# Expert weights loaded behind the first keys of the attention layer ahead of each mixture

**Trace summary.** The page is one execution under the profiler, slowest core; times in us unless marked ns, Lnnn a source line. Parts: engine busy times, 40 slices in busy tenths (PEclk is TensorE's granted clock), DMA queues, the critical chain, the costliest instruction groups (busy, mean ns, idle before and its releaser), DMA issues. The chain is left out here.

```text
span 1874.2 us, 31849 instructions
## 1 busy us (share of the span) xinstructions
PE 1203.5 (64%) x8231; PEld 874.7 (47%) x8233; DVE 1036.5 (55%) x2504; ACT 672.6 (36%) x1337; POOL 631.5 (34%) x800
## 2 busy tenths in 40 slices
PE   3885258997148759335888765688852468898700
PEld 1554235675135424135666543466642335777500
DVE  4774252333669755963566534466736654555443
ACT  2773003332148746460455511255520012333300
POOL 3662004221747501200344310244400004555375
PEclk9997558999569979668899966699965578999955
DMA  3110522221211000001000001100017102444533
GB/s 96 38 34 23 213 84 65 65 64 41 82 38 39 21 1 0 0 1 34 12 12 14 3 10 30 35 12 11 8 36 304 66 17 67 130 122 120 105 101 118
DMA packets 79191, 106.52 MB, mean 57 GB/s; under 512 B 15011, under 2 KB 66060, under 8 KB 77708
## 3 DMA queue, kind: packets, MB, share of 16 engines
q1 hardware_dynamic: 61244, 45.58, 7.8%
q0 software_dynamic: 11136, 30.42, 6.4%
q10 hardware_dynamic: 6736, 29.62, 4.0%
HBM read 81.46 MB, written 24.12 MB: 56 GB/s over the span
## 5 line engine op out<-in xcount | busy, mean ns | idle before, releaser
L342 POOL TENSOR_TENSOR a_t<-a_t,a_mx 128x512 f32<-128x512 f32 x256 | 264.9, 1050 | 139.1 <-DVE a_mx L360 130.9
L354 DVE TENSOR_TENSOR a_t<-a_ps,a_bias 128x512 f32<-128x512 f32 x256 | 171.8, 682 | 43.8 <-PE a_ps L504 43.2
L1395 PE MATMUL f_re_ps<-f_w_in,f_re_xT 128*128 x544 | 188.4, 471 | 0.0
L443 ACT ACTIVATE a_pT<-a_ps 128x512 f32<-128x512 f32 x256 | 151.7, 593 | 81.4 <-PE a_ps L515 81.0
L360 DVE TENSOR_REDUCE a_mx<-a_t 128x4 f32<-128x512 f32 x256 | 167.5, 675 | 0.0
L451 ACT ACTIVATE a_p<-a_t 128x512 f32<-128x512 f32 x256 | 160.9, 628 | 12.1 <-POOL a_t L342 11.7
L515 PE MATMUL a_ps<-ident,a_p 128*128 128x128 f32 x1024 | 153.1, 283 | 0.0
L1283 POOL DMA_INDIRECT f_re_xg<-f_rows_in,f_re_index x136 | 131.4, 966 | 55.6 <-issue 55.0
L526 PE MATMUL a_ps<-a_pT,a_vx 128*32 128x128 f32 x2048 | 108.3, 285 | 50.9 <-DVE a_o_n L382 33.9
L1404 PE MATMUL f_re_ps<-f_w_out,f_re_hT 128*128 x512 | 135.4, 385 | 0.0
L1329 DVE TENSOR_TENSOR f_re_hin<-f_re_ps,f_bias 128x256 f32<-128x256 f32 (+1 forms) x136 | 68.4, 503 | 117.5 <-PE f_re_ps L1395 113.5
(11 more groups left out here) (292 smaller groups left out, 2306.2 us busy)
## 6 DMA issues: line engine op xcount, KB each, us to landing
f_rows_out<-f_re_y SPq DMA_DIRECT2D x136, 128.0 KB, 1.7
f_w_out<-in_L_w ACTq DMA_DIRECT2D x16, 512.0 KB, 15.9
f_w_in<-in_L_w ACTq DMA_DIRECT2D x8, 1024.0 KB, 21.7
a_kM<-in_ctxT SPq DMA_DIRECT2D x256, 16.0 KB, 1.6
a_vraw<-in_ctx SPq DMA_DIRECT2D x32, 128.0 KB, 2.1
f_rows_in<-f_np_xn SPq DMA_DIRECT2D x16, 256.0 KB, 2.2
f_w_in<-in_L_w ACTq DMA_DIRECT2D x8, 512.0 KB, 14.1
a_cT<-in_ctxT SPq DMA_DIRECT2D x64, 64.0 KB, 1.8
```

Source lines behind the costliest of these rows:

```text
L342: nc.gpsimd.tensor_tensor(tc_, tc_, mx[:, c, :].unsqueeze(2).to_broadcast([P, T4, P]), ALU.subtract)\
L354: nc.vector.tensor_tensor(t_sb[:, c, :].rearrange("p (t s) -> p t s", t=T4), ps_s[:, c, :].rearrange("p (t s) -> p t s", t=T4), b.unsqueez ...
L443: nc.scalar.activation(pT[:, c % 2, :, :], ps_t[c % 2].rearrange("p (t s) -> p t s", t=T4), ACT.Copy)\
L1395: last = nc.tensor.matmul(PS[:, 2 + u, 0:FG], xT[:, u, d, :], w_in[:, one(expert(1)), d, :].rearrange("p o n -> p (o n)"), start=(d == 0), ...
```

**Starting point.**

| | before |
|---|---|
| median of 3 runs | 1876.26 us |
| profiled execution, its own time | 1875.89 us |
| its span in the trace | 1874.2 us |
| granted TensorE clock, mean over the span | 0.808 |
| PE busy | 1203.5 us (64%) |
| VectorE busy | 1036.5 us (55%) |
| ScalarE busy | 672.6 us (36%) |
| GpSimd busy | 631.5 us (34%) |
| DMA, mean | 57 GB/s, 106.52 MB |
| expert loads, median us from issue to landing | w_in 14.1 (0.5 MB), 21.7 (1 MB); w_out 15.9 (0.5 MB) |

**Task.**

```python
x = x + _L0_xattn_ref(ctx_1024, ctx_1024, _layernorm(x), mask_Bx1xSxS2_ik1, W_out, b_out)
x = x + _L0_ffn_ref(_layernorm(x), router_w, w1, b1, w2, b2)     # 8 experts, hidden 512, top 2, gelu
x = x + _L1_xattn_ref(...); x = x + _L1_ffn_ref(...)             # attention, quantized gated FFN
x = x + _L2_xattn_ref(...); x = x + _L2_ffn_ref(...)             # attention, LoRA mixture
x = x + _L3_xattn_ref(_layernorm(x), ctx_1024, ctx_1024, mask_Bx1x1xS2_ik0, Wq, bq, Wk, bk, Wv, bv, Wo, bo)
x = x + _L3_ffn_ref(_layernorm(x), gw, gb, w1, b1, w3, b3, w2, b2, ...)  # 32 experts, hidden 128, top 4 of 4 groups, silu gate, shared expert

# one mixture (layer 0)
logits = jnp.einsum('th,eh->te', x, router_w)
topk_logits, topk_idx = jax.lax.top_k(logits, K)
probs = jax.nn.softmax(topk_logits, axis=-1)
combine = zeros.at[jnp.arange(T)[:, None], topk_idx].add(probs)
hmid = jax.nn.gelu(jnp.einsum('th,efh->etf', x, w1) + b1[:, None, :], approximate=False)
y = jnp.einsum('etf,ehf->eth', hmid, w2) + b2[:, None, :]
out = jnp.einsum('eth,te->th', y, combine)
```

**Patch.** The buffers of the expert weights are allocated before the attention layer, and its SyncE queue issues all 16 loads directly behind the keys of batches 0 and 1 and ahead of those of batch 2. The bias is issued by ScalarE in the statistics stage of the mixture, and layer 1's three matrices by SyncE at the start of the routed stage, ahead of its stores. The routed stage waits for the bias (VectorE) and the weights (TensorE) on semaphores of their own.

```diff
@@ -167,12 +167,15 @@
...
             def _(act):
+                if bias_load is not None:
+                    bias_sb, bias, bias_in = bias_load
+                    act.dma_start(bias_sb[:, :, :].rearrange("p e f -> p (e f)"), bias.partition_broadcast(P)).then_inc(bias_in, 16)
                 act.wait_ge(var_ready, 1)
...
 def attention(nc, layer, X, ident, below, parity, ctx, ctxT, scale, mask_kind, mask=None, wq=None, bq=None, wk=None,
-              bk=None, wv=None, bv=None, wo=None, bo=None):
+              bk=None, wv=None, bv=None, wo=None, bo=None, experts_ahead=None):
 
...
@@ -314,8 +317,17 @@
...
                         sp.dma_start(vraw[:, w, :], ctx[one(k), :, :].rearrange("o s d -> (o s) d")).then_inc(ctx_in[w], 16)
+
+                def load_experts(j):
+                    if experts_ahead is not None:
+                        w_in_sb, w_in, w_out_sb, w_out, group, weights_in = experts_ahead
+                        e = bass.ds(group * j, group)
+                        sp.dma_start(w_in_sb[:, e, :, :], w_in[:, e, :, :]).then_inc(weights_in, 16)
+                        sp.dma_start(w_out_sb[:, e, :, :], w_out[:, e, :, :]).then_inc(weights_in, 16)
                 load(0, 0)
                 load(1, 1)
+                for j in range(8):
+                    load_experts(j)
                 with sp.Fori(1, B // 2) as j:
...
@@ -843,8 +855,6 @@
...
                 nc.scalar.activation(e[:, :], gap[:, :], ACT.Exp).then_inc(e_ready, 1)
-                for dst, src in background:
-                    act.dma_start(dst, src).then_inc(arrived, 16)
 
...
@@ -1290,6 +1298,9 @@
...
             def _(sp):
+                for dst, src in after:
+                    sp.dma_start(dst, src).then_inc(later_in, 16)
+
                 def store(k, r):
...
@@ -1367,7 +1380,7 @@
...
             def _(pe):
-                pe.wait_ge(arrived, 16 * loads)
+                pe.wait_ge(weights_in, 16 * B)
 
...
@@ -1491,24 +1504,19 @@
...
         m = Pool(nc, stack, layer)
-        arrived = m.sem("arrived")
-        w_in_sb, bias_sb, w_out_sb = m.sb("w_in", [P, E, KD, FG]), m.sb("bias", [P, E, FG]), m.sb("w_out", [P, E, FT, D])
+        bias_in, later_in = m.sem("bias_in"), m.sem("later_in")
+        bias_sb = m.sb("bias", [P, E, FG])
         combine = m.sb("combine", [P, B, E + shared])
...
         b2_sb = m.sb("b2", [rows, D])
-        GROUP = E // 8
-        background = [(bias_sb[:, :, :].rearrange("p e f -> p (e f)"), bias.partition_broadcast(P))]
-        for g in range(0, E, GROUP):
-            background.append((w_in_sb[:, g:g + GROUP, :, :], w_in[:, g:g + GROUP, :, :]))
-            background.append((w_out_sb[:, g:g + GROUP, :, :], w_out[:, g:g + GROUP, :, :]))
-        rounding = None
+        rounding, after = None, []
         if later is not None:
...
             for k in range(3):
-                background.append((wn[k][:, :].rearrange("p (t n) -> p t n", t=wide // P if k < 2 else KD), sources[k].rearrange("(t p) n -> p t n", p=P)))
+                after.append((wn[k][:, :].rearrange("p (t n) -> p t n", t=wide // P if k < 2 else KD), sources[k].rearrange("(t p) n -> p t n", p=P)))
             rounding = (wn, wT, ident, wide)
...
@@ -1520,17 +1528,17 @@
...
                 loads.append((rb[:, :], router_bias.partition_broadcast(P)))
-            norm_statistics(nc, layer, X, mean, rstd, 1.0, loads)
+            norm_statistics(nc, layer, X, mean, rstd, 1.0, loads, bias_load=(bias_sb, bias, bias_in))
             norm_and_product(nc, layer, X, ident, mean, rstd, rw, logits, XT=XT, small_bias=rb, rows_out=rows_in)
             if gated:
-                route_grouped(nc, layer, logits, combine, chosen, share, E, 8, 4, K, background, arrived)
+                route_grouped(nc, layer, logits, combine, chosen, share, E, 8, 4, K)
             else:
-                route_top2(nc, layer, logits, combine, chosen, share, E, background, arrived)
+                route_top2(nc, layer, logits, combine, chosen, share, E)
             add_product(nc, layer, X, ident, combine, b2_sb, rows)
...
                 experts(nc, layer, X, XT, combine[:, :, E:], shared_blob, shared, F, gated)
-        routed_experts(nc, layer, rows_in, rows_out, gathered[4:], token, tile_expert, w_in_sb, bias_sb, w_out_sb, arrived, len(background),
+        routed_experts(nc, layer, rows_in, rows_out, gathered[4:], token, tile_expert, w_in_sb, bias_sb, w_out_sb, bias_in, weights_in, after, later_in,
                        ident, E, F, gated, TILES)
...
@@ -1923,6 +1931,13 @@
...
 
+def expert_weights(nc, stack, layer, E, n_in, n_out):
+
+    w_in = stack.enter_context(nc.sbuf_tensor(f"{layer}_w_in", [P, E, KD, n_in // KD], F32))
+    w_out = stack.enter_context(nc.sbuf_tensor(f"{layer}_w_out", [P, E, n_out // D, D], F32))
+    return w_in, w_out
+
+
 def program(nc, a, out):
...
@@ -1932,22 +1947,29 @@
...
         gathered = [[stack.enter_context(nc.semaphore(f"{layer}_gathered{k}")) for k in range(12)] for layer in ("f0", "f3")]
+        w12_in, w13_in = [stack.enter_context(nc.semaphore(f"{layer}_weights_in")) for layer in ("f0", "f3")]
         wide = stack.enter_context(ExitStack())
...
         ctx, ctxT = a["ctx"], a["ctxT"]
-        attention(nc, "a0", X, ident, below, parity, ctx, ctxT, 1 / 16, "int_qk", a["mask_qk"], wo=a["L0_woT"], bo=a["L0_bo"])
-        mixture(nc, "f0", X, ident, below, gathered[0], a["L0_router"], None, a["L0_b2"], (a["L0_w1"], a["L0_b1"], a["L0_w2"]), None, 8, 512, 2, False,
+        f0_weights = stack.enter_context(ExitStack())
+        w1_sb, w2_sb = expert_weights(nc, f0_weights, "f0", 8, KD * 512, 4 * D)
+        attention(nc, "a0", X, ident, below, parity, ctx, ctxT, 1 / 16, "int_qk", a["mask_qk"], wo=a["L0_woT"], bo=a["L0_bo"],
+                  experts_ahead=(w1_sb, a["L0_w1"], w2_sb, a["L0_w2"], 1, w12_in))
+        mixture(nc, "f0", X, ident, below, gathered[0], a["L0_router"], None, a["L0_b2"], (w1_sb, a["L0_b1"], w2_sb, w12_in), None, 8, 512, 2, False,
                 later=(wT, (a["L1_gate"], a["L1_up"], a["L1_down"]), 768))
+        f0_weights.close()
         attention(nc, "a1", X, ident, below, parity, ctx, ctxT, 1 / 4, "inverted", (a["mask_bool"], a["mask_boolT"]))
...
         lora(nc, "f2", X, ident, (a["L2_router"], a["L2_loraA"]), a["L2_router_b"], a["L2_base"], a["L2_base_b"], a["L2_loraB"], 8, 8, 2.0)
+        w13_sb, w3o_sb = expert_weights(nc, stack, "f3", 32, KD * 256, D)
         attention(nc, "a3", X, ident, below, parity, ctx, ctxT, 1 / 4, "int_k", a["mask_k"], wq=a["L3_wq"], bq=a["L3_bq_heads"], wk=a["L3_wk"],
-                  bk=a["L3_bk_heads"], wv=a["L3_wv"], bv=a["L3_bv"], wo=a["L3_wo"], bo=a["L3_bo"])
-        mixture(nc, "f3", X, ident, below, gathered[1], a["L3_gw"], a["L3_gb"], a["L3_b2"], (a["L3_w13"], a["L3_b13"], a["L3_w2"]), a["L3_shared"],
+                  bk=a["L3_bk_heads"], wv=a["L3_wv"], bv=a["L3_bv"], wo=a["L3_wo"], bo=a["L3_bo"],
+                  experts_ahead=(w13_sb, a["L3_w13"], w3o_sb, a["L3_w2"], 4, w13_in))
+        mixture(nc, "f3", X, ident, below, gathered[1], a["L3_gw"], a["L3_gb"], a["L3_b2"], (w13_sb, a["L3_b13"], w3o_sb, w13_in), a["L3_shared"],
                 32, 128, 4, True)
```

More of the change, by code:

```diff
@@ L110, in _, with norm_statistics @@
                 pool.wait_ge(made, 2)
-def norm_statistics(nc, layer, X, mean, rstd, scale, loads, zeros=(), ones=()):
+def norm_statistics(nc, layer, X, mean, rstd, scale, loads, zeros=(), ones=(), bias_load=None):
     with ExitStack() as stack:
@@ L824, in top_picks, with route_top2 @@
     c.do(nc.vector.tensor_copy(index_f[:, :, :], index8[:, :, :]))
-def route_top2(nc, layer, logits, combine, chosen, share, E, background, arrived):
+def route_top2(nc, layer, logits, combine, chosen, share, E):
     with ExitStack() as stack:
@@ L872, in softmax_rows, with route_grouped @@
     c.do(nc.vector.tensor_tensor(scores, scores, spread(top, N), ALU.mult))
-def route_grouped(nc, layer, logits, combine, chosen, share, E, GROUPS, TOP_GROUPS, TOP, background, arrived):
+def route_grouped(nc, layer, logits, combine, chosen, share, E, GROUPS, TOP_GROUPS, TOP):
     G = E // GROUPS
@@ L1210, in _, with routed_experts @@
                 run(B - 1, 1, False, True)
-def routed_experts(nc, layer, rows_in, rows_out, gathered, token, tile_expert, w_in, bias, w_out, arrived, loads, ident, E, F, gated, TILES):
+def routed_experts(nc, layer, rows_in, rows_out, gathered, token, tile_expert, w_in, bias, w_out, bias_in, weights_in, after, later_in, ident, E, F, gated, TILES):
     FT, FG = F // P, F * (2 if gated else 1)
@@ L1302, in _ @@
                     sp.wait_ge(stored[r], 16 * (TILES // NG))
+                if after:
+                    sp.wait_ge(later_in, 16 * len(after))
             @block.vector
             def _(dve):
-                dve.wait_ge(arrived, 16 * loads)
+                dve.wait_ge(bias_in, 16)
                 def take_index(k, r):
@@ L1482, in mixture @@
```

(2 more changed lines are left out.)

**Outcome.** Run time went up by 0.91%.

The changed kernel takes 1894.22 us (median of 4 runs, 1890.81 to 1897.3) beside 1876.28 us (4 runs, 1876.09 to 1876.88): ratio 1.0091, 95% interval 1.0072 to 1.0111. The profiled execution took 1897.3 us, the longest of the four; its span is 1895.6 us, its mean granted clock 0.802.

The account below looks back on a forecast made before the run. ScalarE's issuing of expert loads was taken to bound the first mixture's routing stage, and attention's batches to follow without slack. Sum: 1876.3 - 23.0 + 14 + 12 + 1.5 = about 1881 us, range 1869 to 1891; slower 0.55.

Parts of the forecast that it names:

- the stalls: Attention layers: third batch's keys wait behind the 16-load burst, about 14 us in the first layer and 12 us in the last.
- the collisions: Mixtures: later matrices share engines with the routed stage's first gathers, bias with the router's load; 1 to 2 us together.
- The gain: Routing stage: removing ScalarE's expert-load issuing saves 24.10 - 1.08 = 23.0 us in the first mixture, nothing in the second.
- The rate of 410 GB/s: Attention's burst: loads run at about 410 GB/s, so 8.4 MB takes 20.5 us and 12.6 MB takes 30.7 us.
- The other side: Attention layers: keys not held behind the whole burst, each stall some 5 us, kernel near 1865 us; faster given 0.2.

**Why the prediction was wrong.**

Forecast: 1881 us, slower. Measured: 1894.22 us, slower, outside the range of 1869 to 1891 us. The direction and the mechanism of the stalls held. Three terms of the sum were too small: the two stalls, 26 us together where the layers lost 31.0, and above all the collisions, 1.5 us where they cost 8.0.

**The main cause of the measured outcome** is the wait for keys in the two attention layers. The expert loads stand on one queue ahead of the third batch's keys, and the layers grew from 154.9 to 172.3 us and from 211.1 to 224.7 us: 31.0 us, more than the 23.1 us that the change gains. With the same loads spread over the layer, one pair after each two batches, the layers took 152.9 and 207.6 us and the kernel 1860.43 us. With about half the bytes in the burst the first layer lost 7.8 us and the last nothing. With the burst on ScalarE's queue the third batch's keys of the last layer landed in 8.4 us at most, while the burst was still running, instead of 17.0 us. So it is the place in the queue that costs, not the bytes. The Trainium skill, "DMA: Bandwidth & Descriptors", section "Queues, rings and completion order", says that each DMA engine takes a ring's descriptors in order and goes round between the rings of different queues packet by packet; these two landing times agree with it, and so does the delay that remains on a queue of its own. In that run both attention layers were still 11.2 and 6.4 us longer than before, as ScalarE stood idle for 8.7 and 10.8 us while it issued and TensorE waited 6.9 and 6.1 us for it.

**The gain, 23.0 us in the first mixture and none in the second: right.** The first mixture's stages up to the end of routing took 23.1 us less. VectorE's gap behind routing fell from 24.10 to 1.05 us, since ScalarE no longer holds the stage open with its issuing; in the second mixture it stayed at 1.08 us.

**The stalls, 14 and 12 us: right in kind, too small.** The rate of 410 GB/s held. The start of the third batch came 14.7 and 13.8 us late. From the first expert load's issue to the first use of the keys behind the burst 26.1 and 34.3 us passed, where the forecast had 23.3 and 33.0. In the first layer it also took the second batch's values (40.22 us) for the third batch, whose scores ran at 42.50 us in the kernel before; in the changed one they ran at 57.15 us, where the forecast had the keys in place near 55 us. That the stall came out near 14 us is in part luck, as these slips of 2.3 and 2.2 us nearly cancelled. What was missing is what a stall does behind itself: TensorE's granted clock, at 1.00 of full speed (2.4 GHz) before the wait, was 0.50 (1.2 GHz) from 46 us on, the next group of 16 score matmuls took 2.09 us instead of 1.15, and the layer lost 17.4 us, 2.7 more than the stall. TensorE's busy time for the layer's same 1216 matmuls grew by 2.6 us, from 111.66 to 114.24; that refilling the emptied pipeline has no part in the 2.7 us isn't shown. The Trainium skill, "TensorE: Matmul & The Clock Gate", section "What's actually happening", has the slow clock as the idle state and activity as what releases it; this trace agrees, with 2.09 us after an idle time of 15.81 us and 1.15 us from the next batch on. In the last layer the clock stood at 0.50 already in the 4 us before the stall, TensorE's busy time stayed the same (159.34 and 159.39 us), and the loss was the stall itself, 13.6 us.

**The collisions, 1 to 2 us together: the step that failed most, they cost 8.0 us.** The three later matrices, issued at the start of the routed stage, made TensorE wait 10.50 instead of 6.68 us for the first gathered rows, and the stage took 3.7 us more. The bias, 4 MB issued at the start of the second mixture's statistics, delayed the router's small loads, for which the stage waits: VectorE's gap behind it grew from 1.20 to 5.49 us, 4.3 us. The forecast gave both together 1 to 2 us and did not work it out. At its own rate of 410 GB/s, 2.4 MB of matrices and 4.2 MB of bias fill the DMA engines for an estimated 5.8 and 10.2 us, and each stood beside a small transfer that a whole stage waits for. With the bias behind the small loads and the matrices behind the first eight stores, both gaps returned to 1.20 and 6.68 us, but only 1.2 and 2.5 us were won. In the second mixture the bias then held up the stores of the next stage, by 3.1 us; what kept back the rest in the first wasn't traced.

**The sum with the measured terms:** 1876.3 - 23.1 + 17.4 + 13.6 + 8.0 = 1892.2 us, beside 1894.22 us. The traced execution took 1897.3 us: the LoRA mixture (f2), which the change does not touch, took 90.1 instead of 85.6 us at a granted clock of 0.63 instead of 0.68. Over all six traces that stage is 85.5 to 85.6 us or 90.0 to 90.7 us, and the long ones are those of the three kernels that issue all 16 loads in one burst; whether that is chance isn't shown. No term of the forecast allowed for it; whether it makes the whole spread of the other runs wasn't traced.

**The other side, keys not held behind the burst, near 1865 us: did not come.** On one queue the keys waited for all of it.

**What to carry to other kernels.**

Before a prefetch is put ahead of a stream on the same queue, work out when the stream's next transfer is needed and how long the prefetch takes; the difference is the stall, and a burst of 5.2 instead of 12.6 MB was already free in the last layer. A prefetch interleaved with the stream, one slice per round, moved the same 21 MB for nothing and made the kernel 0.8% faster than before. A stage ends with its last small load and with its last issuing queue: large loads belong neither beside the first nor behind the last work of a short stage.

**What the runs showed that was not expected.**

- A queue of its own is no equal share: between 1206 and 1212 us the keys' queue moved 0.10 MB and the burst's 2.40 MB, and the slowest keys took 8.4 us to land, against at most 2.1 us with the loads spread.
- A stage of unchanged code has two lengths: f2 took 85.5 to 85.6 us in three traces (before, loads spread, half the burst) and 90.0 to 90.7 us in the other three (the kernels with all 16 loads in one burst), with a granted clock of 0.68 in the short ones and 0.61 to 0.63 in the long ones. The kernel before, steady within 0.8 us on one chip, ranged from 1873.0 to 1879.69 us on another.
